# Reordered lead-in of the mixture heads in a fused two-layer decoder kernel

**Profile.** How to read it: one execution, slowest core, us unless ns; L and a number is a source line. 1 busy time by engine, 2 the same in 40 slices (tenths; PEclk the granted TensorE clock), 3 DMA queues, 4 the chain that set the end, 5 groups by cost and what they waited for, 6 DMA issues and landing times.

```text
span 277.1 us, 6118 instructions; the slowest of 8 cores (272.7 to 277.1 us)
## 1 busy us (share of the span) xinstructions
PE 238.7 (86%) x2297; PEld 191.0 (69%) x2297; DVE 192.8 (70%) x538; ACT 99.5 (36%) x225; POOL 63.0 (23%) x99
## 2 busy tenths in 40 slices
PE   6599296789984889999999799499799899999994
PEld 2585193679953656677988545277678469999993
DVE  2599999934475597714787927648978448977886
ACT  2445234223132566796231237522424012112220
POOL 2359910050038000001020323348421000000000
PEclk9669869999997799999999959958979999889999
DMA  6699400000000003600000000655796002870000
GB/s 171 202 293 293 176 0 1 2 0 2 0 1 1 2 1 130 237 4 2 0 2 2 0 2 7 248 172 181 247 303 223 0 0 63 275 233 4 0 4 19
DMA packets 6717, 24.28 MB, mean 88 GB/s; under 512 B 1184, under 2 KB 1440, under 8 KB 6176
## 3 DMA queue, kind: packets, MB, share of 16 engines
q1 hardware_dynamic: 6400, 22.40, 25.1%
q10 hardware_dynamic: 288, 1.49, 1.9%
HBM read 23.70 MB, written 0.13 MB: 86 GB/s over the span
## 4 chain that ended last, share of the span: by engine, by line
PE 65%; DVE 23%; issue 4%; ACT 3%; POOL 2%; DMA 1%; POOLq 0%; DVEq 0%; ACTq 0%
PE psum L777 59%; DVE area L1539 4%; DVE area L1489 3%; PE psum L909 2%; DVE area L1701 2%; POOL small_work L1880 2%; PE psum L793 1%; DMA X<-in_x_dram 1%; DVE H L1843 1%; ACT area L707 1%; DVE small_work L1292 1%; PE psum L1021 1%; DVE area L1495 1%; DVE area L1469 1%; DVE X L1611 1%
## 5 line engine op out<-in xcount | busy, mean ns | idle before, releaser
L777 PE MATMUL psum<-area 128*64 128x65 f32 (+7 forms) x1248 | 98.2, 272 | 4.3 <-DVE area L1408 1.4
L777 PEld LDWEIGHTS psum<-area 128*64 128x64 f32 (+5 forms) x1248 | 82.2, 148 | 17.6 <-issue 5.5
L1880 POOL TENSOR_TENSOR small_work<-small_work,pw 128x1 f32<-128x1 f32 (+1 forms) x16 | 9.2, 577 | 113.5 <-DVE small_work L1294 88.9
L1539 DVE TENSOR_REDUCE area<-psum 128x2 f32<-128x512 f32 x32 | 19.8, 674 | 6.7 <-PE psum L777 6.7
L753 ACT ACTIVATE area<-psum 128x128 f32<-128x128 f32 x34 | 9.4, 278 | 36.0 <-PE psum L777 34.8
L707 ACT ACTIVATE area<-psum 128x512 f32<-128x512 f32 x24 | 12.6, 597 | 22.4 <-PE psum L777 22.4
L1701 DVE TENSOR_REDUCE area<-psum 128x2 f32<-128x512 f32 x24 | 15.1, 683 | 5.9 <-PE psum L777 5.8
L620 ACT ACTIVATE area<-psum 128x512 f32<-128x512 f32 x32 | 17.3, 599 | 4.6 <-PE psum L777 4.5
L909 PE MATMUL psum<-identb,area 128*96 128x128 bf16 x128 | 11.9, 255 | 6.5 <-DVE area L1489 6.3
L777 PE MATMUL psum<-AT,w_mamba 128*128 128x128 f32 x128 | 15.8, 278 | 0.8 <-DVE area L1645 0.5
L909 PEld LDWEIGHTS psum<-identb,area 128*96 128x96 bf16 x128 | 10.9, 152 | 8.1 <-DVE area L1489 6.7
(11 more groups left out here) (279 smaller groups left out, 393.7 us busy)
## 6 DMA issues: line engine op xcount, KB each, us to landing
area<-in_experts_dram SPq DMA_DIRECT2D x31, 384.0 KB, 4.4
w_mamba<-in_mamba_dram SPq DMA_DIRECT2D x1, 2816.0 KB, 14.7
w_mamba<-in_mom_dram SPq DMA_DIRECT2D x1, 2440.0 KB, 11.3
w_fexp<-in_fexp_dram SPq DMA_DIRECT2D x1, 2056.0 KB, 22.0
w_w_in<-in_w_in_dram ACTq DMA_DIRECT2D x1, 1288.0 KB, 8.6
w_w_in<-in_experts_dram SPq DMA_DIRECT2D x3, 384.0 KB, 4.4
w_ctx<-in_ctx_dram SPq DMA_DIRECT2D x1, 512.0 KB, 4.9
w_rot<-in_rot_dram SPq DMA_DIRECT2D x1, 512.0 KB, 15.4
```

Of the source, the lines that this page charges most:

```text
L777: return nc.tensor.matmul(out, lhsT, rhs, start=first, stop=last)
L1539: nc.vector.tensor_reduce(b.MX[:, i, h:h + 2], shaped(K.bank(("xs", i, g, p)), (2, T)), AX.X, ALU.max).then_inc(*K.step("vector", ("x_max" ...
L1880: nc.gpsimd.tensor_tensor(out, base, pw[:, 0:out.shape[-1]], ALU.pow).then_inc(*K.step("pool", name))
```

**Timings so far.**

| | us |
|---|---|
| device time, median of 3 runs | 280.16 (279.39 to 294.85) |
| device time of the profiled execution | 278.87 |
| its span on the slowest core (cores: 272.7 to 277.1) | 277.1 |
| PE (TensorE) busy | 238.7 (86%) |
| DVE (VectorE) busy | 192.8 (70%) |
| ACT (ScalarE) busy | 99.5 (36%) |
| POOL (GpSimd) busy | 63.0 (23%) |
| chain that ended last | PE 65%, DVE 23%, issue 4%, ACT 3%, POOL 2% |

**Computes.**

```python
H, D, R, S, K, EV = (8, 32, 6, 2, 2, 2)
q = (x @ Wq).reshape(b, t, H, D).transpose(2, 0, 1, 3)
k = (x @ Wk).reshape(b, t, H, D).transpose(2, 0, 1, 3)
v = (x @ Wv).reshape(b, t, H, DV)
scores = softmax(einsum('hbtd,dn->hbtn', q, Wgate))
w, idx = top_k(scores, K)                       # 2 of 4 routed expansions
w = w / sum(w);  full = one_hot_sum(idx + S, w) # width R
full[..., :S] = 1.0 / S                         # 2 expansions always on
full = full / sum(full)
rw = full.transpose(3, 1, 2, 0);  mask = (rw != 0)
qe, ke = q @ Wq_exp, k @ Wk_exp                 # six expansions of 32 each, per head
qe, ke, ve = qe * mask, ke * mask, v * mask
attn = softmax(einsum('rbqhd,rbkhd->rbhqk', qe, ke) / D ** 0.5)
o = einsum('rbthd,rbth->bthd', einsum('rbhqk,rbkhd->rbqhd', attn, ve), rw)
o = (o * silu(x @ Wg)) @ Wo
```

**Modification.** The keys of heads 0 to 3 are projected in one call ahead of the queries instead of in two pairs; those of heads 4 to 7 in two pairs inside the loop instead of in one call; the query projection of heads 4 to 7 moves from ahead of head 1's maxima into the loop. Head 0's maxima are made between the two halves of the value projection, head 1's between head 0's scores and its shift rows, which become a function of their own. The gate projection is split around the turn of head 0's maxima and takes a bank of the other pair. The negation of the maxima goes from VectorE to ScalarE. The routed weights are worked out once for both tiles, behind the maxima of head 2, instead of once for each tile. Two warm-up groups move: 6 matmuls ahead of head 0's maxima and scores go, 4 ahead of the query and key projections come.

```diff
-WARM = dict(start=12, fT=5, fr=3, aT=1, aem=1, as0=2, at0=4, aoF=4, tT=4,
+WARM = dict(start=12, fT=5, fr=3, aT=1, aq=2, aek=2, aem=1, aoF=4, tT=4,
             tout=3, eT=9, gate_up=3)
...
# scalar, mom_in(i)
                 projected("aq", b.AQ)
                 yield
+                projected("ak", b.AK)
+                yield
                 act.wait_ge(*K.ready("vector", ("a_shifted", i)))
                 nc.scalar.activation(b.r2d[i][1], b.r2d[i][0], ACT.Exp).then_inc(...)
-                yield
-                projected("ak", b.AK)
                 if i == NT - 1:
-                    queries_low(0)
                     raw_keys(0)
                     raw_keys(1)
+                    queries_low(0)
+                    raw_keys(2)
+                    raw_keys(3)
+                    queries(0)
...
# scalar, mom_heads()
+            def mom_rows_out(h):
+                act.wait_ge(*K.ready("tensor", ("am", h)))
+                if h >= 2:
+                    act.wait_ge(*rows_in(h - 2))
+                nc.scalar.activation(b.ANT[h % 2][:, :], K.bank(("am", h))[0:AR, 0:P], ACT.Copy, scale=-1.0).then_inc(...)
...
-                queries(0)
+                mom_rows_out(0)
                 queries_low(1)
                 queries(1)
                 act.wait_ge(*K.ready("tensor", "ag"))
                 nc.scalar.activation(b.AG[:, :], K.bank("ag"), ACT.Tanh, scale=0.5).then_inc(...)
-                raw_keys(2)
-                raw_keys(3)
-                for p in range(2, AH // 2):
-                    queries_low(p)
-                    queries(p)
                 for n in range(AH):
                     for g in range(RH):
                         mom_weights(n, g)
                     if n == 0:
-                        for h in range(HSLOTS, AH):
-                            raw_keys(h)
+                        mom_rows_out(1)
+                        raw_keys(4)
+                        raw_keys(5)
+                        queries_low(2)
+                        queries(2)
+                    if n == 1:
+                        queries_low(3)
+                        queries(3)
+                    if n == 2:
+                        raw_keys(6)
+                        raw_keys(7)
+                    if n + 2 < AH:
+                        mom_rows_out(n + 2)
...
# tensor, mom_in(i)
                 ps = take(("aq", i))
+                stay_warm(ps, "aq", i)
...
                 if i == NT - 1:
+                    mom_raw_keys(0, HSLOTS)
                     mom_queries(0)
-                    mom_raw_keys(0, 2)
+                    mom_masks(0)
                 yield
                 ps = take(("av", i))
                 mm(ps, b.AT[:, 0, own_of(i)], w_av[:, 0, :], True, False)
                 if i == NT - 1:
-                    mom_masks(0)
+                    mom_max(0)
                 mm(ps, b.AT[:, 1, own_of(i)], w_av[:, 1, :], False, True).then_inc(*K.step("tensor", ("av", i)))
...
# tensor, mom_raw_keys(h, n): stay_warm(banks[0], "aek") if h == 0; the calls in mom_max and mom_scores go
# tensor, mom_scores(h) ends behind its scores; mom_shift(h) holds the wait for the rows and their matmuls
...
# tensor, mom_heads()
-                mom_max(0)
                 mom_masks(1)
-                ps = take("ag")
+                ps = take("ag", VALUE_BANKS)
                 pe.wait_ge(*K.ready("pool", "own_turned"))
-                times_rows(ps, b.ATO, w_ag).then_inc(*K.step("tensor", "ag"))
+                mm(ps, b.ATO[:, 0, :], w_ag[:, 0, :], True, False)
                 mom_turn_max(0)
-                mom_raw_keys(2, 2)
+                mm(ps, b.ATO[:, 1, :], w_ag[:, 1, :], False, True).then_inc(*K.step("tensor", "ag"))
                 mom_masks(2)
-                mom_queries(HSLOTS)
-                mom_max(1)
                 for n in range(AH):
                     mom_scores(n)
                     if n == 0:
+                        mom_max(1)
+                    mom_shift(n)
+                    if n == 0:
                         mom_turn_max(1)
                         mom_masks(3)
-                        mom_raw_keys(HSLOTS, HSLOTS)
                     if n + 2 < AH:
                         mom_max(n + 2)
-                    if n + HSLOTS < AH:
-                        mom_masks(n + HSLOTS)
+                    if n >= 1 and n + 3 < AH:
+                        mom_masks(n + 3)
+                    if n == 0:
+                        mom_raw_keys(4, 2)
+                        mom_queries(4)
+                    if n == 2:
+                        mom_raw_keys(6, 2)
                     if n >= 1:
                         mom_weigh(n - 1)
...
# vector: mom_in(0) no longer ends with routed(0); routed() does the eight steps once on [P, NT * AH, 4]
# vector, mom_heads()
                 mom_keys(0)
                 mom_max(0)
-                mom_rows_out(0)
                 mom_keys(1)
+                mom_keys(2)
+                mom_max(1)
                 dve.wait_ge(*K.ready("scalar", "thag"))
                 nc.vector.scalar_tensor_tensor(out=b.AG[:, :], ...)
-                mom_keys(2)
-                mom_max(1)
-                mom_rows_out(1)
-                routed(NT - 1)
                 mom_keys(3)
-                dve.wait_ge(*K.ready("pool", "own_weights"))
-                for n in range(AH):
+                mom_max(2)
+                routed()
+                for n in range(1, AH):
                     if n + 2 < AH:
                         mom_max(n + 2)
-                    if n + HSLOTS < AH:
-                        mom_keys(n + HSLOTS)
+                    if n + 3 < AH:
+                        mom_keys(n + 3)
...
-                    if n + 2 < AH:
-                        mom_rows_out(n + 2)
-                    if n >= 1:
-                        mom_combine(n - 1)
+                    if n == 1:
+                        dve.wait_ge(*K.ready("pool", "own_weights"))
+                    mom_combine(n - 1)
...
# pool, mom_heads(): the same calls in the new order (keys 1, 2, values 0, keys 3, mask 4, own weights, values 1, ...)
```

More of the change, by code:

```diff
@@ L295, in build @@
         b.r1 = [[view(0, 2832 + 16 * k + 8 * i, [P, AH]) for k in range(3)] for i in range(NT)]
+        b.r2w = [view(0, 2576 + 64 * k, [P, NT * AH, 4]) for k in range(4)]
+        b.r1w = [view(0, 2832 + 16 * k, [P, NT * AH]) for k in range(3)]
         b.RWO = view(0, 2880, [P, AH, AR])
@@ L448, in _ @@
             for h in range(AH):
-                sp.wait_ge(*K.ready("vector", ("anm", h)))
+                sp.wait_ge(*K.ready("scalar", ("anm", h)))
                 if h >= HSLOTS:
@@ L709, in mom_weights @@
                                          *K.step("scalar", ("weights_a", h, g), frees=("at", h, g)))
+            def mom_rows_out(h):
+                act.wait_ge(*K.ready("tensor", ("am", h)))
+                if h >= 2:
+                    act.wait_ge(*rows_in(h - 2))
+                nc.scalar.activation(b.ANT[h % 2][:, :], K.bank(("am", h))[0:AR, 0:P], ACT.Copy, scale=-1.0).then_inc(
+                    *K.step("scalar", ("anm", h), frees=("am", h)))
             def mom_heads():
-                queries(0)
+                mom_rows_out(0)
                 queries_low(1)
@@ L1117, in mom_raw_keys @@
                 banks = [take(("aek", h + z)) for z in range(n)]
+                if h == 0:
+                    stay_warm(banks[0], "aek")
                 pe.wait_ge(*K.ready("scalar", ("ak", NT - 1)))
@@ L1145, in mom_max @@
                 banks = [take(("as", h, g)) for g in range(RH)]
-                if h == 0:
-                    stay_warm(banks[0], "as0")
                 pe.wait_ge(*K.ready("scalar", ("qe_low", h // 2)))
@@ L1165, in mom_scores @@
                 banks = [take(("at", h, g)) for g in range(RH)]
-                if h == 0:
-                    stay_warm(banks[0], "at0")
                 pe.wait_ge(*K.ready("scalar", ("qe", h // 2)))
@@ L1174, in mom_scores, with mom_shift @@
                                b.QE[h][part_of(g), e, :], e == 0 and k == 0, False)
+            def mom_shift(h):
                 pe.wait_ge(*rows_in(h))
@@ L1177, in mom_scores @@
                     r = slice(AD * g, AD * g + 1)
-                    mm(banks[g], onesb[r, :], b.NM[h % HSLOTS][r, :, :].unsqueeze(2).broadcast_to([1, ARP, NT, P]),
+                    mm(K.bank(("at", h, g)), onesb[r, :], b.NM[h % HSLOTS][r, :, :].unsqueeze(2).broadcast_to([1, ARP, NT, P]),
                        False, True).then_inc(*K.step("tensor", ("at", h, g)))
@@ L1652, in mom_in, with routed @@
                     nc.vector.tensor_copy(kept[0][:, :, :, :], kept_of(0)).then_inc(*K.step("vector", ("kept", 0)))
[L1653 to L1659, removed]
+            def routed():
+                sel = b.r2w[2]
+                tot, inv = b.r1w[1:3]
                 chain(nc.vector.tensor_reduce(tot, sel, AX.X, ALU.add))
                 chain(nc.vector.reciprocal(inv, tot))
```

(22 more changed lines are left out.)

**Outcome.** The edit saved 1.5% of the run time.

The changed kernel takes 277.7 us (median of 20 runs, 275.06 to 280.93), the kernel before 280.8 us (median of 20 runs). The ratio of the two is 0.9848, with a 95% interval of 0.9822 to 0.9873: 4.3 us, or 1.5%, faster. Disturbed runs are left out of every ratio, but not of the medians. The profiled execution took 275.06 us, with a span of 273.3 us on its slowest core.

A forecast was written before the change was run, and what follows sets the result against it. The prediction took TensorE to bound the lead-in to head 0's scores, then TensorE and VectorE alternately. It summed 3.8 us by head 1's scores and 2.0 us of clock to 5.8 us off 280.16, so 274.4 us, range 270 to 278.5.

The forecast's parts named there:

- 0.7 us back from the idle time ahead of the projections: Before the query projections: TensorE idles 1.12 us behind VectorE's first-tile weights; deferring that work returns 0.7 us.
- The second pair of raw keys, projected together with the first, comes free, 1.10 us: Lead-in: keys of four heads on four row groups last no longer than two heads' keys, saving 1.10 us.
- 3.8 us by head 1's scores: Lead-in through head 1's scores: total saving of 3.8 us from shorter waits, keys and warm-ups.
- 1.04 us of warm-ups out: Before head 0's scores: four warm-up matmuls go, saving 1.04 us.
- less 0.4 us of new ones: Lead-in: the new warm-up matmuls give back about 0.4 us.
- 1.4 us from shorter waits: Between scores of heads 0 and 1: half of TensorE's 1.43 and 1.37 us idle times saved, 1.4 us.
- The early stretch at half clock: From 157.8 us: the stretch at granted clock 0.62 was guessed to stay, with no gain counted.
- 2.0 us back from the clock behind head 1's scores: From 183.1 to 190.4 us, clock 0.58: full clock would save 2.8 us; shorter idle times count for 2.0 us.
- The late keys' 1.1 us and VectorE's lighter load cancel: Later heads: separate keys of heads 6 and 7 cost 1.10 us; VectorE's dropped negations save 1.1 us; net nothing.
- The two clock steps: Clock 0.62 from 157.8 us stays, as a guess; clock 0.58 from 183.1 us improves, giving 2.0 us.

**Why the time went down by 4.3 us, and where the prediction was off.**

The forecast was 274.4 us, in a range of 270 to 278.5; measured were 277.7 us against 280.8, a ratio of 0.9848. Direction and range held, the forecast gain of 5.8 us was 1.5 us too large, and several of its steps failed, in opposite directions.

**The main cause is TensorE's clock in the lead-in**, the stretch from the turn of the second tile's rows to head 0's scores. Before the change TensorE idled 0.51 us ahead of the second tile's query projection and 1.12 us ahead of the projections for the heads. On four of eight cores the granted clock then fell to half (1.2 GHz) for 6.8 us, and these cores took 19.7 to 19.8 us for the lead-in, where the others took 16.46 us at full clock: 3.3 us. The change closes these waits and no core falls: 11.75 us on all eight.

Two experiments bear this out. Filling the same two waits of the old kernel with seven empty matmuls, with the order untouched, gave full clock there on all eight cores and a ratio of 0.9854 (0.9746 to 0.9962). Two parts of the change together, the weights of both tiles worked out late and the four raw keys projected at once ahead of the queries, gave full clock on all eight and 0.9778 (0.9711 to 0.9845), while each alone left half clock on three cores (0.9956) and on five (0.9968). The two kernels in which it worked ran on another chip than the other experiments. The old kernel was timed there and not profiled, so no trace shows that its clock fell on that chip. The median span of its cores was 273.6 us there, against 270.8 us with the waits filled and 269.2 us with the two parts, over the runs that the ratios rest on; that fits a fall on most cores. On the chip of the other experiments four variants of the changed kernel held full clock in the lead-in on all eight cores.

The 3.3 us is what a core loses by the fall, and the program, which ends with its slowest core, need not lose all of it. In the profile of before the slowest core that had kept its clock ended at 275.6 us against 277.1 us, only 1.5 us sooner, because its die took 67 us and not 65 us for the stage behind the heads.

The Trainium skill, "TensorE: Matmul & The Clock Gate", Part 1, says that the gate follows how busy TensorE has recently been, and that the interval in which it looks runs freely of the program. The trace agrees: the same idle times, 0.51 and 1.12 us, left four cores at full clock and put four at half.

**The rest of the new order wins little net.** At full clock it shortens the lead-in from 16.46 to 11.75 us, 4.7 us, in part because work moves out of it: the late queries and head 1's maxima, still in their old place, took 1.45 and 0.40 us in the run with the two parts. Of the 8.0 us won there with the clock, the slowest core gives back 1.1 us up to head 1's scores and 2.8 us between the scores of heads 2 and 3. Up to head 1's scores TensorE idles less than before, but behind the waits of 0.71 and 0.93 us the clock falls 3.6 us after the start of head 0's scores and not 6.4 us after it, and for 13.6 us on four cores and about 10 us on four, where before it was 10.2 us on seven of eight. With these two waits filled with seven empty matmuls, and the late queries where the change puts them, the stretch took 7.0 us on all eight cores, against 8.2 to 9.0 us in the changed kernel and 7.9 us on the slowest core of before. So the loss there is the clock's, and not that of the late queries' place.

From the turn of the second tile's rows to the end of the heads, cores that had kept their clock before took 55.3 to 56.2 us, cores that had lost it 59.0 to 60.0 us, and the cores of the changed kernel 52.6 to 54.9 us. On average that is 1.5 us less for the first and 5.2 us less for the second; of the 3.8 us between them 3.3 us are the half clock in the lead-in.

Point by point:

- **0.7 us back from the idle time ahead of the projections:** it was 1.12 us and became 0.55 us without the new warm-ups, none with them. The late weights alone gave 0.67 us. Held.
- **The second pair of raw keys, projected together with the first, comes free, 1.10 us:** queries and four heads' keys take 2.3 us at full clock, as queries and two heads' keys did, so the mechanism held. In a run of the old kernel with only this part, the lead-in fell by 0.55 us of the 1.10, partly because the wait ahead of the keys was 0.13 us longer. The Trainium skill, "TensorEngine Tiling (Array Packing)", "When to Use Tiling", gives four-fold row tiling for a contraction of 32, and the trace agrees: 16 records of four heads took 1.12 us, 8 records of two heads 1.10 us.
- **3.8 us by head 1's scores:** against cores that had kept their clock before it is 3.6 to 4.7 us (24.3 to 24.6 us before, 19.9 to 20.8 after). The sum held and its split did not. The forecast had 2.4 us of it in the lead-in (0.7 + 1.10 + 1.04 us of warm-ups out, less 0.4 us of new ones), and 4.7 us came, as it left out the work that moves away. Behind head 0's scores it had 1.4 us from shorter waits; the slowest core's idle time there did fall from 3.9 to 1.7 us, but the moved work and the half clock took it up, and the stretch grew by 1.1 us. That the two misses cancel is luck.
- **The early stretch at half clock, 0.62 of full clock on average from 157.8 us on, stays, "as a guess":** this step failed. It was the largest single term on the slowest core, 3.3 us, and it counted as nothing. The larger of the two idle times ahead of it, 1.12 us, was counted as idle time alone.
- **2.0 us back from the clock behind head 1's scores:** failed. From head 1's to head 2's scores TensorE ran at half clock before and after, 6.88 us each time. Before, that half clock began at 179.0 us on the slowest core, so behind the waits of 1.43 and 0.78 us and at the start of the one of 1.37 us. The forecast took shorter idle times for a shorter half clock. When the two waits behind head 0's scores were filled with seven matmuls, those 6.88 us became 4.15 us, at full clock, and the kernel came to 0.9675 of before (0.957 to 0.978).
- **The late keys' 1.1 us and VectorE's lighter load cancel:** failed in size. The projection itself took the forecast 1.11 us, but it waited 0.60 us more for a bank, and the clock fell a second time, for 3.4 us, on seven of eight cores. The stretch went from 5.04 to 7.87 us on the slowest. On the eighth, at full clock, it was 5.87 us. With the four late keys projected in one call, ahead of this stretch, it was 4.2 to 4.9 us on seven of eight cores. VectorE's eight negations less showed in no total: from head 3's scores to the end of the heads it is 19.56 us before and 19.42 after.

The two clock steps and the late keys nearly cancel in the sum: 3.3 us not counted, 2.0 us counted that did not come, 2.8 us of loss not counted. That the number came close is partly luck.

What stays open is what decides the fall when two idle times of about 0.5 us are left. The late weights alone left 0.51 and 0.45 us, and three cores fell; the two parts together left 0.51 and 0.58 us, and the changed kernel without its new warm-ups 0.51 and 0.55 us, and none fell. These are eight cores of one execution each, so chance is not excluded.

**What to carry to other kernels.**

Look at the granted clock of every core over the stretch that a change touches, not only at the slowest core's page: where the same work takes 16.5 us on some cores and 19.7 us on others, the difference is worth more than most reorderings, and a few empty matmuls in the waits tell in one run whether it can be had. When work is moved out of a lead-in, ask which wait is now behind it: here waits of 0.71 and 0.93 us stood behind head 0's scores, and with both filled the way from there to head 2's scores took 11.2 us instead of 15.9 us on the slowest core. And narrow projections over separate row groups are better kept together, since two heads cost as much as four.

**What the runs showed of the hardware.**

The fall of the clock is much longer than the wait that it follows: idle times of 0.5 to 1.4 us were followed by 3.4, 6.8, 10.2 or 13.6 us at half clock, and by 27 us on two cores of two experiments.

In the expert stage the profile shows a third value of the granted clock, 0.81, with TensorE busy all the time. These are windows of core 2 and of core 4 of the kernel before, and of core 4 of the kernel with two parts of the change:

```profile
226.00:236.00 10.00, 10.00 (x85) 9.84 (x84) 8.49 (x43) 2.70 (x11) 0.00 (x0) 1.00 0.18 52
238.00:248.00 10.00, 10.00 (x65) 9.51 (x64) 8.15 (x26) 1.67 (x6) 0.00 (x0) 0.81 0.87 261
```

```profile
232.00:246.00 14.00, 14.00 (x89) 13.27 (x89) 10.56 (x32) 2.50 (x9) 0.00 (x0) 0.81 0.62 197
```

```profile
232.00:246.00 14.00, 14.00 (x108) 13.49 (x107) 12.78 (x45) 2.77 (x10) 0.00 (x0) 1.00 0.78 254
```

All four cores of a die go down, within 1 to 3 us of each other, each counted from its own start. It also ends while the work goes on: core 2 of before is back at 1.00 from 251 us on, with TensorE busy throughout. The stage behind the heads took 65.0 to 65.1 us on one die and 67.0 to 67.2 us on the other in the profile before, and 62.4 to 62.7 us on the chip where the clock stayed at 1.00. The Trainium skill, "TensorE: Matmul & The Clock Gate", Part 1, tells of a peak-current limiter that takes a die to 13/16 of the clock, 0.8125, once three of its cores run dense matmuls. The value and the whole die agree with the trace; on one chip, though, eight cores of two kernels ran the same stage without ever showing 0.81, so it need not come. The stage is up to 4.8 us longer on the cores that show it, which is why each ratio here is taken on one chip.
